# Third row group's diagonal units folded and multiplied within the sweep of a four-layer graph network

## The edit

Row group 2 (the third) gets the fold, hold and multiply tokens (2F, 2D) that row group 0 has; its four sum units (2S or 2V) for the diagonal go, its visit `(2, 2, [L0])` behind the sweep goes, and `(1, 1, [L0])` takes the first place. Two visits that made two products of one load, (1, 2) and (0, 2), are split into visits of one product each. The sweep has 64 loads before and after, and 68 and 72 units; the passes have one visit more. Group 2's fold has an accumulator of its own and goes into the row-sum bank by two fp32 matmuls with ones. Held units may lie in any buffer. The `_AT` offsets of these steps are changed.

```diff
-SWEEP_ORDER = ("0F 0F 0F 0S 0F 10 0S 0S 0S 0V 0S 0V 0D 1V 0V 0S 10 0D 0S 1S 0V 0V 0D 10 1S 0D 1S 10 20 1V 20 20 30 1S 30 1S 2S 1V 1S 20 1S 21 21 1V 21 2S 30 1V 30 2S 21 31 2V 31 2S 31 31 2V 2S 32 2V 3V 32 3S 32 3S 32 3S")
+SWEEP_ORDER = ("0F 0F 0F 0S 0F 0S 10 0S 0S 0V 0S 0V 0D 1V 0V 10 0S 0D 0S 1S 0V 0V 0D 10 1S 0D 1S 10 20 20 1V 20 30 1S 30 1S 2F 1V 1S 2F 20 1V 21 1S 2F 21 30 2F 1V 30 21 21 31 31 2S 31 2V 31 2V 32 2D 32 2D 2S 3S 32 32 3S 2D 3S 2D 3S")
-def first_summed(i):
-    return i + ("%dF" % i in SWEEP_ORDER)
+WHOLE_ROWS = []
+FOLD_AT = (1, 0, 1, 0)
+def first_summed(i, k):
+    return i + ("%dF" % i in SWEEP_ORDER and (i, k) not in WHOLE_ROWS)
...
-PASSES = [[(2, 2, [L0]), (3, 3, [L0]), (2, 3, [L0]), (1, 1, [L0]), (1, 3, [L0, L1]), (1, 2, [L0, L1]), (0, 3, [L0, L1]), (0, 2, [L0, L1]), (0, 1, [L0]), (0, 1, [L1])],
+PASSES = [[(1, 1, [L0]), (3, 3, [L0]), (2, 3, [L0]), (1, 2, [L0]), (1, 3, [L0, L1]), (1, 2, [L1]), (0, 3, [L0, L1]), (0, 2, [L0]), (0, 2, [L1]), (0, 1, [L0]), (0, 1, [L1])],
...
 def slots():
...
+            last = RAW + HELD if unit < SWEEP - VU else RAW
+            out.append(min((s for s in range(last) if not holds[s]), key=lambda s: used[s]))
+            holds[out[-1]] = sums == SUMS_ON["F"]
...
-ROW_STATS_AT = (1, 2, 2, -2)
-ROW_COPY_AT = (18, 3, 2, 1)
-ROW_SPREAD_AT = (0, 3, 2, 1)
-ROW_BASE_AT = (3, 4, 4, 2)
-PART_SUM_AT = [3, 1, 1, 0, 3, 1, 2, 0, 0, 0, 1]
-PART_HIGH_AT = [0, 1, 2, 2, 5, 5, 2, 2, 2, 3, 3]
-PART_LOW_AT = [2, 1, 2, 1, 1, 4, 2, 3, 3, 3, 3]
+ROW_STATS_AT = (1, 2, -4, -1)
+ROW_COPY_AT = (18, 3, 2, 2)
+ROW_SPREAD_AT = (0, 3, 1, 1)
+ROW_BASE_AT = (3, 3, 5, 2)
+PART_SUM_AT = [3, 1, 0, 0, 3, 1, 1, 0, 0, 0, 1]
+PART_HIGH_AT = [0, 1, 2, 2, 4, 5, 2, 2, 2, 3, 3]
+PART_LOW_AT = [2, 1, 2, 1, 1, 5, 2, 3, 2, 3, 3]
...
-BIAS_AT = [SWEEP + at for at in (27, 27, 6, 12)]
+BIAS_AT = [SWEEP + at for at in (28, 20, 9, 9)]
...
-        fold = ybuf[:, 0:GC]
+        fold = [ybuf[:, i * GC:(i + 1) * GC] for i in range(2)]
...
+            def add_to_fold(unit, half):
+                g = LOADS[unit][0]
+                n = JB * folds_before(unit) + half
+                mine, new = fold[g % 2], landed_in(unit)[:, bass.ts(half, GC)]
+                wait(dve, dve_folds, n)
+                if unit == FOLDS[g][0] and half == 0:
+                    wait(dve, fold_summed, sum(len(f) > 0 for f in FOLDS[:g - 1]) if g > 1 else 0)
+                    nc.vector.tensor_copy(mine, new).then_inc(dve_folds, 1)
+                else:
+                    nc.vector.tensor_tensor(mine, mine, new, ALU.add).then_inc(dve_folds, 1)
...
             def fold_rows(g):
-                pe.wait_ge(dve_folds, 2 * sum(len(f) for f in FOLDS[:g + 1]))
-                for b in range(GB):
-                    last = nc.tensor.matmul(row_sums(g)[:, b:b + 1], fold[:, bass.ts(b, P)], ones[:, 0:1],
-                                            start=True, stop=True)
+                pe.wait_ge(dve_folds, JB * (folds_before(FOLDS[g][-1]) + 1))
+                if SHARED[g]:
+                    for c in range(CH):
+                        last = nc.tensor.matmul(bank(row_bank(g) + c), ones[:, :], fold[g % 2][:, bass.ts(c, BANK)],
+                                                start=False, stop=False)
+                else:
+                    for b in range(GB):
+                        last = nc.tensor.matmul(row_sums(g)[:, b:b + 1], fold[g % 2][:, bass.ts(b, P)], ones[:, 0:1],
+                                                start=True, stop=True)
                 last.then_inc(fold_summed, 1)
```

More of the change, by code:

```diff
@@ L26 @@
 LAYER = [0, 1, 2, 2, 3]
-SWEEP_ORDER = ("0F 0F 0F 0S 0F 10 0S 0S 0S 0V 0S 0V 0D 1V 0V 0S 10 0D 0S 1S 0V 0V 0D 10 1S 0D 1S 10 20 1V 20 20 30 1S 30 1S 2S 1V 1S 20 1S 21 21 1V 21 2S 30 1V 30 2S 21 31 2V 31 2S 31 31 2V 2S 32 2V 3V 32 3S 32 3S 32 3S")
+SWEEP_ORDER = ("0F 0F 0F 0S 0F 0S 10 0S 0S 0V 0S 0V 0D 1V 0V 10 0S 0D 0S 1S 0V 0V 0D 10 1S 0D 1S 10 20 20 1V 20 30 1S 30 1S 2F 1V 1S 2F 20 1V 21 1S 2F 21 30 2F 1V 30 21 21 31 31 2S 31 2V 31 2V 32 2D 32 2D 2S 3S 32 32 3S 2D 3S 2D 3S")
 PARTS = ([(g, [k]) for g in range(2) for k in range(VU)] + [(2, [0, 1]), (2, [2, 3])] + [(3, [0, 1, 2, 3])])
 SUMS_ON = {"S": "rows by act", "V": "rows by dve", "F": "rows by fold"}
+ADDED = "rows by addition"
 HELD = VU
-def first_summed(i):
-    return i + ("%dF" % i in SWEEP_ORDER)
+WHOLE_ROWS = []
+FOLD_AT = (1, 0, 1, 0)
+def first_summed(i, k):
+    return i + ("%dF" % i in SWEEP_ORDER and (i, k) not in WHOLE_ROWS)
 def sweep():
@@ L47, in sweep @@
     kept = {i: list(range(VU)) for i in range(NG)}
-    rest = {i: [(j, k) for k in range(VU) for j in range(first_summed(i), NG)] for i in range(NG)}
+    rest = {i: [(j, k) for k in range(VU) for j in range(first_summed(i, k), NG)] for i in range(NG)}
     shared = {(i, j): list(range(VU)) for i in range(NG) for j in range(i)}
@@ L59, in sweep @@
         else:
-            out.append((i, int(what), shared[i, int(what)].pop(0), [L0], "rows"))
+            j = int(what[0])
+            out.append((i, j, shared[i, j].pop(0), [L0], ADDED if what.endswith("+") else "rows"))
     return out
-PASSES = [[(2, 2, [L0]), (3, 3, [L0]), (2, 3, [L0]), (1, 1, [L0]), (1, 3, [L0, L1]), (1, 2, [L0, L1]), (0, 3, [L0, L1]), (0, 2, [L0, L1]), (0, 1, [L0]), (0, 1, [L1])], [(2, 3, [L1]), (3, 2, [L1]), (0, 0, [L1]), (2, 1, [L1]), (1, 1, [L1]), (1, 0, [L1]), (2, 2, [L1]), (2, 0, [L1, L2]), (3, 0, [L1, L2]), (3, 3, [L1]), (3, 1, [L1, L2])], [(3, 1, [L2T]), (3, 0, [L2T]), (3, 2, [L2T]), (2, 0, [L2T]), (2, 1, [L2T]), (3, 3, [L2T]), (3, 2, [L2]), (3, 3, [L2]), (2, 3, [L2T]), (2, 2, [L2T]), (2, 2, [L2]), (2, 1, [L2]), (2, 3, [L2, L3]), (1, 2, [L2T]), (1, 1, [L2T]), (1, 2, [L2]), (1, 3, [L2T]), (1, 0, [L2T]), (1, 1, [L2]), (1, 2, [L3]), (1, 3, [L2]), (1, 3, [L3]), (1, 0, [L2]), (0, 3, [L2T]), (0, 0, [L2T]), (0, 1, [L2T]), (0, 2, [L2T]), (0, 1, [L2, L3]), (0, 2, [L2, L3]), (0, 3, [L2]), (0, 0, [L2]), (0, 3, [L3])], [(3, 3, [L3]), (3, 1, [L3]), (1, 1, [L3]), (1, 0, [L3]), (3, 2, [L3]), (3, 0, [L3]), (2, 2, [L3]), (0, 0, [L3]), (2, 1, [L3]), (2, 0, [L3])]]
+PASSES = [[(1, 1, [L0]), (3, 3, [L0]), (2, 3, [L0]), (1, 2, [L0]), (1, 3, [L0, L1]), (1, 2, [L1]), (0, 3, [L0, L1]), (0, 2, [L0]), (0, 2, [L1]), (0, 1, [L0]), (0, 1, [L1])], [(2, 3, [L1]), (3, 2, [L1]), (0, 0, [L1]), (2, 1, [L1]), (1, 1, [L1]), (1, 0, [L1]), (2, 2, [L1]), (2, 0, [L1, L2]), (3, 0, [L1, L2]), (3, 3, [L1]), (3, 1, [L1, L2])], [(3, 1, [L2T]), (3, 0, [L2T]), (3, 2, [L2T]), (2, 0, [L2T]), (2, 1, [L2T]), (3, 3, [L2T]), (3, 2, [L2]), (3, 3, [L2]), (2, 3, [L2T]), (2, 2, [L2T]), (2, 2, [L2]), (2, 1, [L2]), (2, 3, [L2, L3]), (1, 2, [L2T]), (1, 1, [L2T]), (1, 2, [L2]), (1, 3, [L2T]), (1, 0, [L2T]), (1, 1, [L2]), (1, 2, [L3]), (1, 3, [L2]), (1, 3, [L3]), (1, 0, [L2]), (0, 3, [L2T]), (0, 0, [L2T]), (0, 1, [L2T]), (0, 2, [L2T]), (0, 1, [L2, L3]), (0, 2, [L2, L3]), (0, 3, [L2]), (0, 0, [L2]), (0, 3, [L3])], [(3, 3, [L3]), (3, 1, [L3]), (1, 1, [L3]), (1, 0, [L3]), (3, 2, [L3]), (3, 0, [L3]), (2, 2, [L3]), (0, 0, [L3]), (2, 1, [L3]), (2, 0, [L3])]]
 def visits():
@@ L85 @@
 for _kind in ("rows", "cols"):
-    assert sorted((g, j, k) for g, j, k, _, sums in LOADS if sums.startswith(_kind)) == ALL
+    assert sorted((g, j, k) for g, j, k, _, sums in LOADS if sums.startswith(_kind)
+                  and ((g, k) not in WHOLE_ROWS or j != g or sums != SUMS_ON["F"])) == ALL
 COLUMNS_DONE = 1 + max(unit for unit, load in enumerate(LOADS) if load[4] == "cols")
@@ L98 @@
 SHARED = [[u for u in range(SWEEP) if LOADS[u][0] == g and LOADS[u][4] == "rows"] for g in range(NG)]
-FOLDS = [[u for u in range(SWEEP) if LOADS[u][0] == g and LOADS[u][4] == SUMS_ON["F"]] for g in range(NG)]
+FOLDS = [[u for u in range(SWEEP) if LOADS[u][0] == g and LOADS[u][4] in (SUMS_ON["F"], ADDED)] for g in range(NG)]
+assert all(us[0] < FOLDS[g][-1] + FOLD_AT[g] <= us[-1] for g, us in enumerate(SHARED) if us and FOLDS[g])
 SHARED_END = [1 + max(us, default=-1) for us in SHARED]
@@ L105, in slots @@
 def slots():
-    out, used, held_by = [], [-1] * (RAW + HELD), [-1] * HELD
+    out, used, holds = [], [-1] * (RAW + HELD), [False] * (RAW + HELD)
     for unit, (g, j, k, products, sums) in enumerate(LOADS):
-        if sums == SUMS_ON["F"]:
-            out.append(RAW + k)
-        elif sums == "held":
+        if sums == "held":
             out.append(out[LOADS.index((g, j, k, [], SUMS_ON["F"]))])
+            holds[out[-1]] = False
         else:
[L114 to L119, removed]
+            last = RAW + HELD if unit < SWEEP - VU else RAW
+            out.append(min((s for s in range(last) if not holds[s]), key=lambda s: used[s]))
+            holds[out[-1]] = sums == SUMS_ON["F"]
         used[out[-1]] = unit + (PRODUCT_LAG if products else 0)
@@ L130, in landings, with folds_before @@
     return sum(SLOT[u] == SLOT[unit] for u in LOADED if u <= unit)
+def folds_before(unit):
+    return sum(load[4] in (SUMS_ON["F"], ADDED) for load in LOADS[:unit])
 def last_use_before(unit):
@@ L224 @@
 DEGREES_AT = 25
```

(57 more changed lines are left out.)

## What the kernel has to compute

```python
h = relu(layernorm(x)); A_hat = adj + eye; d = A_hat.sum(1) ** -0.5
x = x + (d[:, None] * A_hat * d[None, :]) @ h @ W.T + b            # L0: needs all row sums
h = relu(layernorm(x)); x = x + gru(relu(adj @ h @ Wm.T + bm), h)  # L1
h = relu(layernorm(x))
x = x + (adj / rowsum) @ h @ W_in + (adj.T / colsum) @ h @ W_out   # L2, L2T
h = relu(layernorm(x)); x = x + relu(inv_deg * (a*adj + (1-a)*eye) @ h @ W.T + b)  # L3
```

## The kernel as it stood

| | before |
|---|---|
| median of 3 runs | 1072.13 us (1071.66 to 1073.62) |
| profiled execution | 1073.42 us, span 1071.6 us |
| TensorE matmul busy | 1023.0 us, 95% of the span |
| VectorE, ScalarE busy | 869.6 us (81%), 746.7 us (70%) |
| DMA moved | 337.25 MB, mean 315 GB/s |

### Profiler output for the unedited kernel

How to read it: one execution, slowest core, us unless ns; L and a number is a source line. 1 busy time by engine, 2 the same in 40 slices (tenths; PEclk the granted TensorE clock), 3 DMA queues, 4 the chain that set the end, 5 groups by cost and what they waited for, 6 DMA issues and landing times.

```text
span 1071.6 us, 13132 instructions
## 1 busy us (share of the span) xinstructions
PE 1023.0 (95%) x4672; PEld 845.5 (79%) x4672; DVE 869.6 (81%) x1134; ACT 746.7 (70%) x1076; POOL 56.8 (5%) x46
## 2 busy tenths in 40 slices
PE   1499899999999999999999999999999999999997
PEld 1388787888888888788888888888888888888886
DVE  5696787897768999955789899869798964889897
ACT  3788668864346886846577788768777954787683
POOL 0211112010000000000000000000000000000000
PEclk9999999999999999999999999999999999999999
DMA  9999999975548978645568999869999965999982
GB/s 382 422 420 420 421 419 408 342 287 196 197 168 322 379 285 312 224 157 200 193 243 312 387 353 353 314 253 383 362 387 383 362 262 196 361 360 386 345 331 102
DMA packets 47440, 337.25 MB, mean 315 GB/s; under 512 B 5392, under 2 KB 5648, under 8 KB 6928
## 3 DMA queue, kind: packets, MB, share of 16 engines
q1 hardware_dynamic: 47376, 336.42, 82.0%
HBM read 334.30 MB, written 2.10 MB: 314 GB/s over the span
## 4 chain that ended last, share of the span: by engine, by line
PE 92%; DMA 5%; ACT 1%; DVE 1%; issue 0%; SPq 0%; ACTq 0%; DVEq 0%
PE acc L1301 52%; PE acc L1330 26%; DMA raw<-a_cols 5%; PE E L1187 3%; PE acc L1260 2%; PE E L1310 2%; PE E L1324 2%; PE E L1208 1%; PE E L1207 1%; PE E L1206 1%; PE acc L1282 1%; PE E L1172 1%; PE E L1197 1%; PE E L1158 1%; PE acc L1306 0%
## 5 line engine op out<-in xcount | busy, mean ns | idle before, releaser
L1123 DVE TENSOR_TENSOR a_low<-raw,a_high 128x1024 fp32r<-128x1024 f32 x536 | 623.3, 1218 | 99.9 <-ACT a_high L797 75.0
L797 ACT CAST a_high<-raw 128x1024 fp32r<-128x1024 f32 x408 | 405.5, 1056 | 120.6 <-issue 66.9
L1301 PE MATMUL acc<-a_high,h_high 128*128 128x512 f32 x1240 | 390.6, 396 | 21.1 <-DVE h_low L990 18.0
L1301 PE MATMUL acc<-a_high,h_low 128*128 128x512 f32 x1240 | 386.7, 393 | 0.0
L1330 PE MATMUL acc<-a_low,h_high 128*128 128x512 f32 x1184 | 314.8, 390 | 0.0
L1301 PEld LDWEIGHTS acc<-a_high,h_high 128*128 128x128 f32 x1240 | 230.5, 189 | 70.2 <-DVE h_low L990 21.6
L1301 PEld LDWEIGHTS acc<-a_high,h_low 128*128 128x128 f32 x1240 | 231.7, 189 | 48.7
L1330 PEld LDWEIGHTS acc<-a_low,h_high 128*128 128x128 f32 x1184 | 221.7, 188 | 46.6
L795 ACT ACTIVATE a_high<-raw 128x1024 fp32r<-128x1024 f32 x128 | 134.8, 1057 | 57.2 <-issue 43.8
L635 POOL TENSOR_TENSOR rstd<-veps,mhalf 128x8 f32<-128x8 f32 x12 | 27.9, 2321 | 736.0 <-DVE veps L824 736.0
L783 ACT ACTIVATE raw<-raw 128x1024 f32<-128x1024 f32 x36 | 37.7, 1051 | 20.1 <-DMA raw<-a_cols 20.1
(11 more groups left out here) (130 smaller groups left out, 638.8 us busy)
## 6 DMA issues: line engine op xcount, KB each, us to landing
raw<-a_rows SPq DMA_DIRECT2D x204, 1024.0 KB, 4.9
raw<-a_cols SPq DMA_DIRECT2D x95, 1024.0 KB, 5.8
held<-a_rows SPq DMA_DIRECT2D x12, 1024.0 KB, 15.5
held<-a_cols SPq DMA_DIRECT2D x5, 1024.0 KB, 15.4
x<-x_in SPq DMA_DIRECT2D x4, 512.0 KB, 15.0
out<-x SPq DMA_DIRECT2D x3, 512.0 KB, 7.2
par<-params SPq DMA_DIRECT2D x1, 707.5 KB, 17.6
out<-x SPq DMA_DIRECT2D x2, 256.0 KB, 2.0
```

Source lines behind the costliest of these rows:

```text
L797: nc.scalar.copy(target, source).then_inc(act_half, 1)
L1123: nc.vector.tensor_tensor(low_in(unit)[:, bass.ts(jb, GC)], new[:, bass.ts(jb, GC)], a_high[:, h % HIGH, :].bitcast(F32), ALU.subtract).th ...
L1301: last = nc.tensor.matmul(acc[:, r.bank, bass.ts(c, BANK)], part[:, b, :], a_high[:, (JB * s + jb) % HIGH, bass.ts(c, BANK)], start=unit = ...
```

## Timing with the edit

Change in run time: +0.91%.

The changed kernel took 1082.17 us (median of four runs, 1080.64 to 1082.70), the kernel before beside it 1071.89 us (1071.44 to 1073.62): 1.0091 times as long, 95% interval 1.0079 to 1.0103, or 10.3 us slower. The span of the profiled execution grew by 9.0 us, from 1071.6 to 1080.6 us.

The account below looks back on a forecast made before the run. TensorE, fed by loads in the sweep and saturated later, was taken to bound the kernel. 1072.1 us + 2.5 (gap one load later) + 0.5 = 1075 us; range 1068 to 1081 us.

Parts of the forecast that it names:

- the forecast's 2.5 + 0.5 us: Over the whole kernel: 2.5 us for the sweep's gap ending later, plus 0.5 us, added to 1072.1 us.
- The loads feed TensorE in the sweep: In the sweep: loads at 420 GB/s, 2.5 us per 1.05 MB, feed TensorE, otherwise nearly always busy from about 40 us.
- later stages keep it saturated: Behind the sweep: TensorE stays saturated, so only how much later or earlier it stands when loads stop limiting it counts.
- The gap at 131 us: In the sweep: the one 3.1 us gap ends one load later, about 133.7 instead of 131.2 us, +2.5 us.
- the forecast's strongest way to a gain: Later units and new matmuls leave no gap long enough for the clock to fall: about 3 us back, 1069 us; faster 0.24.
- The fold's 1.8 us of matmuls: In the sweep: two new fp32 matmuls of 512 columns, about 1.8 us, hidden in the gap's 2.5 us.
- Small waits of VectorE in the split visits: In the two split visits: small waits of VectorE may add up to 1 us.

## Afterwards

### Why the prediction was wrong

The direction was right and the size was not: 1075 us with a range to 1081 was forecast, 1082.17 us came, and the forecast's 2.5 + 0.5 us were in truth 10.3 us.

The main cause: the changed kernel makes TensorE wait in two new places. In the sweep the units that are multiplied and summed at once (the shared units) are loaded later, and it runs dry four times between 100 and 116 us (5.2 us, where the kernel before has one wait of 3.1 us at 131 us). Behind the sweep it waits 3.43 us for VectorE to take a finished sum out of a PSUM bank, and then runs at the lower clock for a while. With only the sweep's loads put back in their old places the kernel took 1077.32 us (4.9 us less); with only that take placed one unit earlier it took 1079.40 us (2.8 us less); with both, 1075.36 us (6.8 of the 10.3 us). The 3.6 us that stay against the kernel before are about what the split visits cost alone, 2.9 us. The sizes are good to one or two microseconds: in the trace with the earlier take, 1.35 us of the gain lie ahead of anything that the edit moves.

- *The loads feed TensorE in the sweep; later stages keep it saturated, so what counts is how late the loads leave it.* The first half was right. The waits at 100 to 116 us vanished when the loads were put back, though the four folds on VectorE stayed, so it is where the shared units and folds stand, not that there are folds. The second half failed: 5.2 of the 9.0 us by which the span grew were lost behind the sweep, from the last matmuls of the visit (3, 3) on, and the largest part there was TensorE's wait of 3.43 us for VectorE and the lower clock behind it.
- *The gap at 131 us ends one load later, at 133.7 us: +2.5 us.* This step failed by looking at one unit. The late part, the last of the second group's states, did come at 133.8 us (VectorE's last step on it began at 133.41 us and took 0.42 us). But the shared units from the tenth on were also loaded later: loads 37, 39, 42, 43, 46 and 47 in place of 36, 38, 39, 41, 43 and 45. The kernel before had less than one load's time of slack there: the tenth unit came one load later, which is 2.5 us at 420 GB/s, and TensorE waited 1.3 us for it. TensorE ran dry at each of the first three, and was at the sixteenth only at 137.5 us. Up to the last matmuls of (3, 3) the loss was 3.8 us. That no gap would be long enough for the clock to fall, the forecast's strongest way to a gain, did not come either: the clock fell behind the wait of 2.63 us at 115.6 us. With the loads put back the longest new wait in the sweep was 0.88 us, and up to (3, 3) that kernel was 1.3 us faster than the one before.
- *The fold's 1.8 us of matmuls hide in that wait.* The size was right: the two took 1.88 us in the timeline. The hiding was wrong: TensorE came so late that there was no wait behind them to hide in, and they delayed the work behind them by 1.7 us. What that cost in the end stays open: with these matmuls cut to one column the kernel took 1079.47 us, but the interval of that run overlaps the changed kernel's; in its trace the last row sums of the sweep came 1.85 us earlier, and the last matmuls of (3, 3) only 0.28 us.
- *Small waits of VectorE in the split visits, up to 1 us.* The splits by themselves were priced too low: put into the kernel before and nothing else, they cost 2.9 us (1075.15 beside 1072.26 us), as VectorE was busy without a break and its subtractions came 1.8 us late. In the changed kernel no such wait is seen; a larger one, which the forecast didn't have, comes first and seems to cover it. This is argued and not isolated, but the sizes fit: with the larger wait cut to 0.48 us, short waits for VectorE appear behind it, and of the 5.2 us lost behind (3, 3) some 3 us stay (3.2 us with the take earlier, 3.0 us with the loads put back too).
- *Missed: the handover of the bank.* `acc` holds two sums at a time. With (1, 1) first, row group 1's sum stays open in one bank until (1, 3), so (3, 3) and (2, 3) follow each other in the other, with no visit between. Before, (2, 2) had already opened the sum to which (2, 3) adds, and the next to need the bank that (3, 3) freed was (1, 1), a visit of four units later. The order of the visits in the diff said so; the forecast counted matmuls, loads and subtractions and never asked which bank each visit opens in. With the sum taken out one unit earlier the wait fell from 3.43 to 0.48 us, and 2.0 of the 5.2 us behind (3, 3) went; with the bias additions moved out of its way instead, the wait fell to 1.2 us and 2.8 us went.

### What to carry to other kernels

When the order of visits changes, write down for each accumulator bank which sum closes in it and which opens next: a handover without a visit between needs the take near the front of the other engine's queue, ahead of work that nobody waits for. In a stretch fed by loads, compare the load number of every consumer, not only of the one that waited before: in this sweep, where one load's shift was more than the slack, three shifted consumers each brought a wait of their own. And a cost can sit hidden behind a larger wait, so that removing the larger one gains less than its length.

### What the runs showed of the hardware that was not expected

The granted clock fell behind bursts of small matmuls, and not each time. Each kernel here spreads row sums three times in the sweep, with 16 matmuls of one column each time, 1.94 us together. The third burst, for the sweep's last row sums, comes behind a wait of 0.84 us: at 178.8 us in the kernel before, at 190.3 us in the changed kernel and at 187.4 us in the run that only takes the sum of (3, 3) out one unit earlier. Busy time and granted clock (the third number from the end) of the stretch behind it, of the kernel before, the changed kernel and the earlier take, in this order:

```profile
178.00:184.00 6.00, 5.17 (x27) 4.64 (x28) 5.93 (x11) 5.97 (x11) 2.32 (x1) 0.80 1.01 419
```

```profile
190.00:196.00 6.00, 5.69 (x35) 5.06 (x36) 2.72 (x5) 6.00 (x11) 0.00 (x0) 1.00 0.35 122
```

```profile
190.00:196.00 6.00, 6.00 (x25) 4.95 (x24) 5.15 (x21) 5.79 (x10) 0.00 (x0) 0.72 0.89 332
```

The granted clock fell in the first and third and held in the second, though the wait and the small matmuls behind it are the same. The wait is not needed for it either. The first two bursts have none ahead of them, and in the changed kernel the clock fell behind the second:

```profile
146.88 1.94 PE L1186 MATMUL E<-ones,work 1*128 1x1 f32 x16
```

```profile
148.00:154.00 6.00, 6.00 (x24) 4.89 (x24) 5.07 (x8) 2.43 (x6) 2.24 (x2) 0.72 0.92 314
```

Behind the second burst of the kernel before (143.4 us) it held: 1.00 from 143 to 149 us. Behind the first it held in these two kernels and fell in the run with the earlier take (84.8 us; 0.72 from 88 to 94 us). In the sweep, a wait of 2.63 us was followed by the lower of the two levels (1.2 GHz, pairs of matmuls at 1.05 us), and one of 2.16 us in the run with the earlier take by the full 2.4 GHz (the pairs behind it took 0.70 and then 0.62 us). The changed kernel and the run with the earlier take have the same code up to the end of (3, 3), and yet their traces differ there by 1.35 us. So a gain of one or two microseconds can't be read from one profiled execution.

The Trainium skill says in "TensorE: Matmul & The Clock Gate", section "Part 1: The HAM clock gate", that the number of slow matmuls varies from run to run in one and the same kernel. The runs agree: over the ten runs of the kernel before with only its two visits split, the mean granted clock was 0.992 to 0.997, and the time went with it: the two at 0.997 took 1073.41 and 1073.95 us, the three at 0.992 took 1077.13 to 1077.56 us. And the changed kernel and the run with the earlier take, on the same code up to there, were granted 1.00 and 0.72 from 190 to 196 us.
